# Splitting a SwiGLU weight load between two DMA queues: wa on SyncE's, wb on GpSimd's

## The chip, the cores and the metric

The kernel runs on one Trainium2 chip, on all 8 of its cores, each with its own half of one sequence. The metric is the device time of one execution, in microseconds, of the slowest core. The same program runs on every core.

## The reference

A layer over x of shape (4, 8192, 1024): an attention-like part in the frequency domain, then a mixture of experts, each behind a layer norm and with a residual. Cut to what matters here, the second part:

```python
flat = layernorm(x).reshape(S, 1024)
shared = swiglu(flat @ w_in.T) @ w_out.T            # hidden size 2048
# gates: 2 groups of 4 experts, top 2 of 8 -> w_se[S, 8]
h = swiglu(flat @ w1.T)
routed = sum(h * w_se[:, e:e+1] @ w2[e].T for e in range(8))
out = x + shared + routed
# swiglu(z): a, b = split(z, 2); silu(a) * b
```

So there are two SwiGLU products of the same form (w_in and w1), one product with w_out, and eight with w2[e], all over all tokens.

## The kernel before

Each core owns 4096 tokens. The first third of the time (to about 1468 us) is the frequency-domain part; it writes x1 (the input with the first residual) to device memory, as x1s. On GpSimd's queue it also starts thirteen conversions of the weights to bf16, to wabs (w_in and w1, a and b halves apart, in 16 pieces of 128 hidden columns) and to w2s (w_out as slot 0, the experts as slots 1 to 8). They count up s_cvt.

The second part runs over 4 chunks of 1024 tokens (c = 0 to 3), each a run of stages:

- **Layer norm** (s1_chain, L837 to L863): per tile of 128 tokens a 512 KB load x1t<-x1s on SyncE's queue, statistics on VectorE, a reciprocal root on ScalarE, normalization on VectorE. Two x1t buffers; the load of tile i+2 waits for tile i. In chunk 0 all eight tiles stand at the head of the chunk. For the later chunks tile e is done in expert slot e of the chunk before.
- **Transposes and gates** (L879 to L983): eight transposes on TensorE, evacuated by ScalarE to hiT; small matmuls for the gate logits; then the gating of eight tiles (s1_gate), a chain that goes back and forth between VectorE and ScalarE.
- **The a/b stage**, twice: kind 0 with w_in, kind 1 with w1 (L987 to L1037). 16 groups each, counted on by gidx over the whole kernel, so chunk c has groups 32c to 32c+31. A group loads wa and wb (256 KB each, the two halves of one wab buffer, of which there are two), does 16 matmuls for a (L1013) and 16 for b (L1019), a SiLU on ScalarE (L1026) and a product on VectorE (L1035) into hsT. That product counts sv_sT up, and the load of group gidx waits for sv_sT >= gidx-1, the product of the group two before. Two pairs of PSUM tiles alternate.
- **The shared slot**, between the kinds (L1038 to L1073): acc<-x1s (4 MB, L1042, SyncE's queue) and w2s slot 0 (L1051, GpSimd's queue, two halves of 2 MB), then 8 tiles of 32 matmuls (L1062), each added into acc.
- **Eight expert slots**, behind kind 1 (L1074 to L1108): w2s slot 1+e (L1083, GpSimd's queue, two halves of 2 MB), 8 tiles of 32 matmuls (L1095), each scaled by its gate and added into acc (L1103). w2 has two 4 MB buffers; the load for slot k waits until slot k-2 has been used (st_r).
- **Output** (L1110, L1111): a 4 MB write out<-acc on SyncE's queue. In program order the next chunk's wab loads stand behind it.

Each engine executes its instructions in program order, a waiting DMA issue included. Before the change GpSimd's program in this part holds only the w2 loads (L1051 and L1083) and the two small gate loads at the start; SyncE's holds all others.

Of the kernel before, what the change touches and what calls it, by code (L numbers as in the profile page):

```python
# [17 lines left out]
D = 1024  # L18
# [63 lines left out]
def build_nc(T=4096, TP=4096, CH=1024):  # L82
# [38 lines left out]
    PE, DVE, ACT, SP, PL = nc.tensor, nc.vector, nc.scalar, nc.sync, nc.gpsimd  # L121

    with ExitStack() as glob:
        sem = lambda name: glob.enter_context(nc.semaphore(name))
# [11 lines left out]
        s_cvt = sem("s_cvt")  # L136
# [49 lines left out]
        with ExitStack() as stA:  # L186
# [17 lines left out]
            with ExitStack() as stF:  # L204
# [61 lines left out]
                CVT = 16 * 13  # L266
# [474 lines left out]
        s_ac = sem("s_ac")  # L741
        s_out = sem("s_out")
        s_wg = sem("s_wg")
        s_wab = [sem(f"s_wab{i}") for i in range(2)]
        s_x1t = [sem(f"s_x1t{i}") for i in range(2)]
        s_w2 = [sem(f"s_w2{i}") for i in range(2)]
        st_tb = sem("st_tb")
# [8 lines left out]
        sv_sT = sem("sv_sT")  # L756
# [7 lines left out]
        with ExitStack() as stB:  # L764
# [5 lines left out]
            wab_b = [sbB(f"wab_{i}", [128, 2 * D], BF16) for i in range(2)]  # L770
# [59 lines left out]
            for c in range(NCH):  # L830
# [157 lines left out]
                for kind in range(2):  # L988
                    wa_d, wb_d2 = (wabs_d.ap()[2 * kind], wabs_d.ap()[2 * kind + 1])
                    for hc in range(16):  # L990
                        gidx = (c * 2 + kind) * 16 + hc
                        bi = gidx % 2
                        pa, pb = (ps_a, ps_b) if (gidx % 2 == 0) else (ps_tb, ps_r)
                        sil = sil_b[:, (gidx % 2) * D:(gidx % 2) * D + CH]
                        if gidx == 0:
                            SP.wait_ge(s_cvt, CVT)
                        if gidx >= 2:
                            SP.wait_ge(sv_sT, gidx - 1)
                        SP.dma_start(wab_b[bi][:, 0:D], wa_d[hc]).then_inc(s_wab[bi], 16)
                        SP.dma_start(wab_b[bi][:, D:2 * D], wb_d2[hc]).then_inc(s_wab[bi], 16)  # L1000
                        PE.wait_ge(s_wab[bi], 32 * (gidx // 2 + 1))
                        if gidx >= 2:
                            PE.wait_ge(sv_sT, gidx - 1)
                        if kind == 0 and hc == 0:
                            PE.wait_ge(sc_gl, c + 1)
                        if kind == 0 and hc <= 1:
                            PE.wait_ge(sc_ev, TPC * (c + 1))
                        if kind == 1 and hc <= 1:
                            PE.wait_ge(sv_acc, c * RPC + TPC)
                        WL = min(512, CH)  # L1010
                        for dc in range(8):
                            for h in range(CH // WL):
                                PE.matmul(pa[:, WL * h:WL * (h + 1)],  # L1013
                                          wab_b[bi][:, dc * 128:(dc + 1) * 128],
                                          hiT[:, dc * CH + WL * h: dc * CH + WL * (h + 1)],
                                          start=(dc == 0), stop=(dc == 7))
                        for dc in range(8):
                            for h in range(CH // WL):
                                mi = PE.matmul(pb[:, WL * h:WL * (h + 1)],  # L1019
                                               wab_b[bi][:, D + dc * 128: D + (dc + 1) * 128],  # L1020
                                               hiT[:, dc * CH + WL * h: dc * CH + WL * (h + 1)],
                                               start=(dc == 0), stop=(dc == 7))
                        mi.then_inc(st_ab, 1)
                        n_ab += 1
                        ACT.wait_ge(st_ab, n_ab)
                        ACT.activation(sil, pa[:, 0:CH], ACTF.Silu)  # L1026
                        ACT.drain()
                        ACT.nop().then_inc(sc_sil, 1)  # L1028
                        DVE.wait_ge(sc_sil, n_ab)
                        if hc == 0:  # L1030
                            if kind == 0 and c > 0:
                                DVE.wait_ge(st_r, c * RPC)
                            if kind == 1:
                                DVE.wait_ge(st_r, c * RPC + TPC)
                        DVE.tensor_mul(hsT[:, hc * CH:(hc + 1) * CH], sil, pb[:, 0:CH])  # L1035
                        DVE.drain()
                        DVE.engine_nop().then_inc(sv_sT, 1)  # L1037
                    if kind == 0:  # L1038
                        if c > 0:
                            SP.wait_ge(s_out, 16 * c)  # L1040
                            SP.wait_ge(sv_fin, c)
                        SP.dma_start(acc3, x1r[c], ).then_inc(s_ac, 16)  # L1042
                        kw = c * 9
                        bw = kw % 2
                        if kw == 0:
                            PL.wait_ge(s_cvt, CVT)
                        if kw >= 2:
                            cc, jj = divmod(kw - 2, 9)
                            PL.wait_ge(st_r, cc * RPC + (jj + 1) * TPC)
                        for h2 in range(2):  # L1050
                            PL.dma_start(w2_b[bw][:, h2 * 8 * D:(h2 + 1) * 8 * D],  # L1051
                                         w2s_d.ap()[0, :, h2 * 8 * D:(h2 + 1) * 8 * D]
                                         ).then_inc(s_w2[bw], 16)
                        for i in range(TPC):
                            pr = ps_r if (n_r % 2 == 0) else ps_tb
                            PE.wait_ge(sv_sT, c * 32 + 16)
                            PE.wait_ge(s_w2[bw], 32 * (kw // 2 + 1))
                            if n_r >= 2:
                                PE.wait_ge(sv_acc, n_r - 1)
                            for hc in range(16):  # L1060
                                for h in range(2):
                                    mi = PE.matmul(pr[:, 512 * h:512 * (h + 1)],  # L1062
                                                   hsT[:, hc * CH + i * 128: hc * CH + (i + 1) * 128],
                                                   w2_b[bw][:, hc * D + 512 * h: hc * D + 512 * (h + 1)],
                                                   start=(hc == 0), stop=(hc == 15))
                            mi.then_inc(st_r, 1)
                            n_r += 1
                            DVE.wait_ge(st_r, n_r)
                            DVE.wait_ge(s_ac, 16 * (c + 1))
                            DVE.tensor_add(acc[:, i * D:(i + 1) * D],  # L1070
                                           acc[:, i * D:(i + 1) * D], pr[:, :])
                            DVE.drain()
                            DVE.engine_nop().then_inc(sv_acc, 1)  # L1073
                for e in range(NE):  # L1074
# [3 lines left out]
                    bi = gw % 2  # L1078
# [94 lines left out]
```

## Time and profile before

| | us |
|---|---|
| runs before | 4655.43, 4660.88, 4808.5 |
| median | 4660.88 |
| the profiled execution, its own time | 4654.86 |
| its span on the slowest core | 4653.8 |
| spans of the eight cores | 4635.8 to 4653.8 |
| TensorE matmul busy in the span | 3850.3 (83%) |
| VectorE, ScalarE busy | 1092.1 (23%), 515.4 (11%) |

The times in the rows are microseconds from the start of the span, on the slowest core. Durations in the row of an engine are its busy time; for a DMA issue they are the time of the issuing engine, and the time to landing is given apart. "PE" is TensorE's matmul, "PEld" its weight load, "DVE" VectorE, "ACT" ScalarE, "POOL" GpSimd, "SPq" SyncE's queue. PEclk is the granted clock as a share of full speed. A wait for several things is put down to what came last by the profile.

### The profile page before, as it was taken

How to read it: one execution, taken by the hardware profiler on the slowest of the kernel's cores; microseconds unless marked ns; L12 is line 12 of the kernel's file. 1: busy time of each engine (PE TensorE's matmuls, PEld its weight loads, DVE VectorE, ACT ScalarE, POOL GpSimd, SP SyncE). 2: the span in 40 equal slices, each digit the busy share in tenths (PEclk: the TensorE clock that was granted, in tenths of full speed). 3: DMA queues.
4: the chain of work that ended last, by engine and by line, in shares of the span. 5: the costliest groups of instructions: out<-in, count | busy, mean ns of one | idle time of the engine just before them, and what ended most of it. 6: DMA issues, size and time to landing. Idle time of an engine off the chain costs nothing.

```text
span 4653.8 us, 46478 instructions; the slowest of 8 cores (4635.8 to 4653.8 us)
## 1 busy us (share of the span) xinstructions
PE 3850.3 (83%) x17976; PEld 1710.1 (37%) x17976; DVE 1092.1 (23%) x2177; ACT 515.4 (11%) x789; POOL 54.8 (1%) x106
## 2 busy tenths in 40 slices
PE   3568623149995699999889999969999996999998
PEld 1213201014442344444434444434444443444443
DVE  0150311024453311222221122231122223111111
ACT  1110101024442201000010100011000001010000
POOL 0000000000000000000000000000000000000000
PEclk8769866579997799999889999989999997999999
DMA  5330599981213122121313122133222213220121
GB/s 91 77 122 0 65 118 121 117 122 55 64 55 132 50 89 97 75 89 77 118 55 109 59 82 82 77 121 106 77 77 82 82 73 104 86 100 37 73 92 53
DMA packets 79065, 391.16 MB, mean 84 GB/s; under 512 B 9712, under 2 KB 9712, under 8 KB 67072
## 3 DMA queue, kind: packets, MB, share of 16 engines
q0 software_dynamic: 14240, 220.32, 20.9%
q1 hardware_dynamic: 63616, 167.80, 10.7%
q8 instruction: 146, 2.39, 0.2%
q14 instruction: 71, 0.58, 0.0%
q10 hardware_dynamic: 992, 0.07, 0.0%
HBM read 423.81 MB, written 88.08 MB: 110 GB/s over the span
## 4 chain that ended last, share of the span: by engine, by line
PE 76%; another core or an unknown queue 7%; DMA 6%; DVE 5%; issue 2%; ACT 2%; DVEq 1%; ACTq 0%; POOL 0%; SPq 0%; POOLq 0%
PE ps_r L1095 19%; PE ps_tb L1095 19%; PE ps_a L1013 5%; PE ps_b L1019 4%; PE ps_tb L1013 4%; PE ps_r L1019 4%; PE ps_r L1062 2%; PE ps_kv L355 2%; PE ps_tb L1062 2%; PE ps_id L355 2%; PE ps_id L511 2%; PE ps_q L355 2%; DMA xf<-x 1%; PE ps_tr L555 1%
## 5 line engine op out<-in xcount | busy, mean ns | idle before, releaser
L1095 PE MATMUL ps_r<-w,hsT 128*128 128x512 bf16 x4096 | 908.3, 380 | 11.0 <-DVEq L1037 11.0
L1095 PE MATMUL ps_tb<-w,hsT 128*128 128x512 bf16 x4096 | 904.9, 379 | 0.0
L1095 PEld LDWEIGHTS ps_r<-w,hsT 128*128 128x128 bf16 x4096 | 401.1, 98 | 497.9 <-issue 17.3
L1095 PEld LDWEIGHTS ps_tb<-w,hsT 128*128 128x128 bf16 x4096 | 401.0, 98 | 483.0
L355 PE MATMUL ps_kv<-wtk_b,xT_b 128*128 128x512 bf16 x512 | 133.5, 420 | 308.2 <-ACT xT_b L352 308.2
L1013 PE MATMUL ps_a<-hiT,wab 128*128 128x512 bf16 x1024 | 250.6, 401 | 142.5 <-DMA wab<-wabs 135.0
L1103 DVE SCALAR_TENSOR_TENSOR acc<-ps_tb,wse,acc 128x1024 f32<-128x1024 f32 x128 | 164.3, 1284 | 719.7 <-PE ps_tb L1095 719.7
L1103 DVE SCALAR_TENSOR_TENSOR acc<-ps_r,wse,acc 128x1024 f32<-128x1024 f32 x128 | 164.3, 1284 | 641.6 <-PE ps_r L1095 641.6
L1013 PE MATMUL ps_tb<-hiT,wab 128*128 128x512 bf16 x1024 | 231.4, 379 | 1.6 <-DMA wab<-wabs 1.4
L1019 PE MATMUL ps_r<-hiT,wab 128*128 128x512 bf16 x1024 | 231.5, 379 | 0.0
L1019 PE MATMUL ps_b<-hiT,wab 128*128 128x512 bf16 x1024 | 231.5, 379 | 0.0
L1013 PEld LDWEIGHTS ps_a<-hiT,wab 128*128 128x128 bf16 x1024 | 103.1, 102 | 281.3 <-issue 176.5
L355 PEld LDWEIGHTS ps_kv<-wtk_b,xT_b 128*128 128x128 bf16 x512 | 53.5, 106 | 384.0 <-issue 335.8
L1035 DVE TENSOR_TENSOR hsT<-sil_b,ps_b 128x1024 bf16<-128x1024 bf16 x64 | 78.2, 1222 | 389.1 <-ACTq L1028 387.8
L1035 DVE TENSOR_TENSOR hsT<-sil_b,ps_r 128x1024 bf16<-128x1024 bf16 x64 | 78.2, 1221 | 344.0 <-ACTq L1028 343.3
L1013 PEld LDWEIGHTS ps_tb<-hiT,wab 128*128 128x128 bf16 x1024 | 99.9, 98 | 123.3 <-issue 3.6
L1019 PEld LDWEIGHTS ps_r<-hiT,wab 128*128 128x128 bf16 x1024 | 100.3, 98 | 120.8
L1019 PEld LDWEIGHTS ps_b<-hiT,wab 128*128 128x128 bf16 x1024 | 100.2, 98 | 120.9
L850 ACT ACTIVATE rc<-ag,eps_c 128x1 f32<-128x1 f32 x32 | 9.4, 294 | 1208.9 <-DVEq L847 1208.8
L284 DVE BATCH_NORM_STATS2 stats<-xf 128x6 f32<-128x512 f32 x64 | 44.5, 695 | 412.5 <-DMA xf<-x 352.3
L1026 ACT ACTIVATE sil_b<-ps_a 128x1024 bf16<-128x1024 f32 x64 | 65.5, 1024 | 634.2 <-PE ps_b L1019 634.1
L511 PE MATMUL ps_id<-gm_b,qnT_b 128*128 128x512 bf16 x512 | 128.5, 409 | 1.4 <-ACT qnT_b L499 1.4
(202 smaller groups left out, 2562.4 us busy)
## 6 DMA issues: line engine op xcount, KB each, us to landing
w<-w2s POOLq DMA_DIRECT2D x72, 2048.0 KB, 11.8
wab<-wabs SPq DMA_DIRECT2D x256, 256.0 KB, 2.9
w2s<-w2T POOLq DMA_DIRECT2D x8, 4096.0 KB, 378.6
xf<-xp SPq DMA_DIRECT2D x32, 512.0 KB, 3.4
xf<-x SPq DMA_DIRECT2D x32, 512.0 KB, 4.1
x1s<-x_sb SPq DMA_DIRECT2D x32, 512.0 KB, 5.0
x1t<-x1s SPq DMA_DIRECT2D x32, 512.0 KB, 9.0
acc<-x1s SPq DMA_DIRECT2D x4, 4096.0 KB, 15.2
```

Source lines behind the costliest of these rows:

```text
L284: DVE.bn_stats(stats[:, 0:6], xsrc(g)[:, 0:512])
L355: return PE.matmul(ps[:, 512 * h:512 * (h + 1)], xt[:, dc * 128:(dc + 1) * 128], wt[:, dc * D + 512 * h: dc * D + 512 * (h + 1)], start=(d ...
L511: mi = PE.matmul(ps_id[:, 512 * h:512 * (h + 1)], qnT_b[:, fc * 128:(fc + 1) * 128], gm_b[:, fc * D + 512 * h: fc * D + 512 * (h + 1)], st ...
L555: mi = PE.matmul(ps[:, 512 * h:512 * (h + 1)], xln_all[:, pt * D + dc * 128: pt * D + (dc + 1) * 128], xln_all[:, pt * D + 512 * h: pt * D ...
L850: ACT.activation(rc2[:, 2 * i + 1:2 * i + 2], ag2[:, 2 * i + 1:2 * i + 2], ACTF.Ln, bias=eps_c[:, 0:1])
L1013: PE.matmul(pa[:, WL * h:WL * (h + 1)], wab_b[bi][:, dc * 128:(dc + 1) * 128], hiT[:, dc * CH + WL * h: dc * CH + WL * (h + 1)], start=(dc ...
L1019: mi = PE.matmul(pb[:, WL * h:WL * (h + 1)], wab_b[bi][:, D + dc * 128: D + (dc + 1) * 128], hiT[:, dc * CH + WL * h: dc * CH + WL * (h + 1)],
L1026: ACT.activation(sil, pa[:, 0:CH], ACTF.Silu)
L1035: DVE.tensor_mul(hsT[:, hc * CH:(hc + 1) * CH], sil, pb[:, 0:CH])
L1062: mi = PE.matmul(pr[:, 512 * h:512 * (h + 1)], hsT[:, hc * CH + i * 128: hc * CH + (i + 1) * 128], w2_b[bw][:, hc * D + 512 * h: hc * D + ...
L1095: mi = PE.matmul(pr[:, 512 * h:512 * (h + 1)], hsT[:, hc * CH + i * 128: hc * CH + (i + 1) * 128], w2_b[bi][:, hc * D + 512 * h: hc * D + ...
L1103: DVE.scalar_tensor_tensor(acc[:, i * D:(i + 1) * D], pr[:, :], wse[:, i * NE + e: i * NE + e + 1], acc[:, i * D:(i + 1) * D], ALU.mult, A ...
```

## The change

The wb load of each group is issued by GpSimd instead of SyncE, at the place in program order at which SyncE issued it, so ahead of the w2 loads that follow each kind. It waits for the same product (sv_sT), and for s_cvt once. wa and wb have a semaphore pair each. TensorE waits for wa ahead of the a matmuls and for wb between the a and the b matmuls. Nothing else differs: the same bytes go to the same buffers, and the w2 loads keep their own text.

```diff
-        s_wab = [sem(f"s_wab{i}") for i in range(2)]
+        s_wa = [sem(f"s_wa{i}") for i in range(2)]
+        s_wb = [sem(f"s_wb{i}") for i in range(2)]
@@
                         if gidx == 0:
                             SP.wait_ge(s_cvt, CVT)
+                            PL.wait_ge(s_cvt, CVT)
                         if gidx >= 2:
                             SP.wait_ge(sv_sT, gidx - 1)
-                        SP.dma_start(wab_b[bi][:, 0:D], wa_d[hc]).then_inc(s_wab[bi], 16)
-                        SP.dma_start(wab_b[bi][:, D:2 * D], wb_d2[hc]).then_inc(s_wab[bi], 16)
-                        PE.wait_ge(s_wab[bi], 32 * (gidx // 2 + 1))
+                            PL.wait_ge(sv_sT, gidx - 1)
+                        SP.dma_start(wab_b[bi][:, 0:D], wa_d[hc]).then_inc(s_wa[bi], 16)
+                        PL.dma_start(wab_b[bi][:, D:2 * D], wb_d2[hc]).then_inc(s_wb[bi], 16)
+                        PE.wait_ge(s_wa[bi], 16 * (gidx // 2 + 1))
@@
                                           start=(dc == 0), stop=(dc == 7))
+                        PE.wait_ge(s_wb[bi], 16 * (gidx // 2 + 1))
                         for dc in range(8):
```

## Rows read from the trace of the kernel before

**Rows 1.** Windows: stretch, busy us of each engine (instructions), PEclk, DMA share, GB/s.
```profile
1529.00:1682.00 153.00, 116.18 (x514) 51.18 (x515) 44.62 (x184) 22.45 (x33) 0.00 (x0) 0.87 0.23 79
...
1854.00:2298.00 444.00, 443.80 (x2048) 200.65 (x2047) 99.29 (x96) 5.26 (x17) 7.36 (x14) 1.00 0.19 74
2298.00:2464.00 166.00, 126.86 (x656) 59.95 (x656) 45.87 (x185) 30.45 (x42) 1.05 (x2) 0.85 0.37 126
```

**Rows 2.** Line L1013, its idle time before and what ended it: us, times.
```profile
  DMA wab<-wabs: 136.4, 17
```

**Rows 3.** Timeline, third group of chunk 0, then chunk 1: start, us, instruction [idle before].
```profile
1577.49 5.86 PE L1013 MATMUL ps_a<-hiT,wab 128*128 128x512 bf16 x16 [31.84 <-DMA wab<-wabs]
...
2327.11 6.51 PE L1013 MATMUL ps_a<-hiT,wab 128*128 128x512 bf16 x16 [15.37 <-DMA wab<-wabs]
...
2354.48 1.02 ACT L1026 ACTIVATE sil_b<-ps_a 128x1024 bf16<-128x1024 f32 x1
...
2357.75 0.32 SPq L999 DMA_DIRECT2D wab<-wabs  x1
...
2361.25 6.50 PE L1013 MATMUL ps_a<-hiT,wab 128*128 128x512 bf16 x16 [17.27 <-DMA wab<-wabs]
```

**Rows 4.** Tile w, the two 2 MB loads issued in 2298:2300, beside the output write.
```profile
DMA to landing us min/median/max: 9.8/14.3/18.8
```

**Rows 5.** Timeline, last three groups of kind 1 in chunk 0, and expert 0.
```profile
1840.04 0.32 SPq L999 DMA_DIRECT2D wab<-wabs  x1
...
1840.94 18.07 SPq L837 DMA_DIRECT2D x1t<-x1s  x3
1844.11 3.62 PE L1013 MATMUL ps_tb<-hiT,wab 128*128 128x512 bf16 x16
...
1845.56 1.22 DVE L1035 TENSOR_TENSOR hsT<-sil_b,ps_b 128x1024 bf16<-128x1024 bf16 x1 [5.68 <-ACTq L1028]
...
1853.93 8.75 PE L1095 MATMUL ps_r<-w,hsT 128*128 128x512 bf16 x32 [2.75 <-DVEq L1037]
```

**Rows 6.** Timeline of POOL: w2 issues at the second half's start and chunk 1's.
```profile
1469.68 1.09 POOL L1051 DMA_DIRECT2D w<-w2s  x2
...
2298.34 1.05 POOL L1083 DMA_DIRECT2D w<-w2s  x2 [54.20 <-PE ps_tb L1095]
```

**Rows 7.** Page, DMA issues: wab loads, KB each, median us to landing.
```profile
wab<-wabs SPq DMA_DIRECT2D x256, 256.0 KB, 2.9
```

**Rows 8.** Tile w, the two 2 MB loads issued in 2243:2245, with nothing beside them.
```profile
DMA to landing us min/median/max: 7.6/9.7/11.9
```

**Rows 9.** Page, DMA issues: the acc load of the shared slot.
```profile
acc<-x1s SPq DMA_DIRECT2D x4, 4096.0 KB, 15.2
```

**Rows 10.** Tile w, the two loads issued in 1911:1915, one x1t load beside them.
```profile
DMA to landing us min/median/max: 9.1/11.8/14.5
```

**Rows 11.** Line L1051, its two loads in 1465:1520, x1t and gate loads around them.
```profile
DMA to landing us min/median/max: 11.6/14.9/18.3
```

**Rows 12.** Timeline, first tile of the shared slot in chunk 1.
```profile
2464.37 7.07 PE L1062 MATMUL ps_r<-w,hsT 128*128 128x512 bf16 x32 [2.97 <-DVEq L1037]
```

**Rows 13.** Timeline, layer-norm chains of chunk 0: the first, the sixth, the last.
```profile
1475.53 0.69 DVE L842 BATCH_NORM_STATS2 st<-x1t 128x6 f32<-128x512 f32 x1 [0.17 <-issue]
...
1507.60 0.69 DVE L842 BATCH_NORM_STATS2 st<-x1t 128x6 f32<-128x512 f32 x1 [0.17 <-issue]
...
1514.86 0.69 DVE L842 BATCH_NORM_STATS2 st<-x1t 128x6 f32<-128x512 f32 x1 [0.47 <-DMA x1t<-x1s]
```

**Rows 14.** Line L837, x1t loads issued in 1500:1512.
```profile
DMA to landing us min/median/max: 3.2/3.7/4.2
```

**Rows 15.** Tile acc, the last output write, issued in 4640:4645.
```profile
DMA to landing us min/median/max: 11.7/11.7/11.7
```

**Rows 16.** Page, DMA queues, POOL's and SP's: packets, MB, share of 16 engines.
```profile
q0 software_dynamic: 14240, 220.32, 20.9%
q1 hardware_dynamic: 63616, 167.80, 10.7%
```

## The prediction

> **What bounds the kernel now.** I read the table by stages first. The second half works in four chunks of 1024 tokens. In the eight-expert stretch TensorE is busy 443.8 of 444 us [rows 1], so nothing there can be won by moving a load. Loose are the stretches that begin a chunk: 116.2 busy of 153 us in chunk 0 and 126.9 of 166 us in chunk 1 [rows 1]. Then the waits of the a/b matmuls: 17 waits for a wab transfer, 136.4 us together [rows 2]. The timeline puts seven of them at chunk starts: 31.84 us in chunk 0, 15.37 and 17.27 us in chunk 1 [rows 3], and such a pair within 1.5 us of these in chunks 2 and 3 each, about 130.5 us in all. Some 6 us are left for all the other groups: in steady state the wab loads are hidden.
>
> The reader has to see what the long waits hang on. In chunk 1 the third group's wab load is issued at 2357.75, once L1035 has made hsT, and the SiLU before it at 2354.48 stands behind the gating of eight tiles in ACT's order [rows 3]. The load lands 3 us later and TensorE starts at 2361.25. That wait is named DMA, but its length is set by the gating chain. The 15.37 us before it are a real transfer wait: the loads sat behind the 4 MB output write on SP's queue while POOL's queue moved 4 MB of w2 [rows 3, 4].
>
> **Steady state.** Call T the moment at which hsT releases a wab buffer. SP issues wa at T=1840.04 for 0.32 us, and wb behind it; TensorE starts that group at T+4.07 (1844.11), its b half 3.45 us later, at T+7.5; the stage behind the last group starts at 1853.93, T+13.9 [rows 5]. The change takes the second issue out of the way of the first half and gives wb until T+7.5. On POOL an issue takes 0.53 us, two 1.05 to 1.09 [rows 6]. For 256 KB from POOL's queue the trace has no row. Bounds: the 2.9 us landing of SP's own wab loads [rows 7], and the 7.6 us of a first 2 MB on POOL's queue, whose second 2 MB lands 4.8 us later [rows 8]; by that slope 256 KB take about 3.4 us. So wb lands at T+3.9, between T+3.4 and T+8.1, against T+7.5: hidden. Gain: about 0.6 us at each of four restarts behind the gating chain and half of the 6 us of small waits, together 5 us (0 to 8).
>
> **What moves on POOL's queue.** This is where the cost is. POOL runs its instructions in order, and wb loads now stand before w2 loads in it. The shared expert's w2 (L1051) stands behind the 16 wb issues of kind 0, expert 0's (L1083) behind the 16 of kind 1, and each wb issue waits for hsT. A w2 load that ran a slot ahead (chunk 1's expert 0 went out at 2298.34, when the chunk began; chunk 0's shared one at 1469.68, before the chunk's first matmul [rows 6]) now goes out at T of the last group, behind its wb issue: first half at T+0.53, second at T+1.06, and TensorE needs both at T+13.9. Behind the delayed w2 stand the next kind's wb loads, which have the 55 us of the shared slot, and expert 1's w2, which has expert 0's: nothing for these. Experts 2 to 7 keep their places.
>
> Alone, the second half lands 11.9 us after its issue [rows 8], at T+13.0: 0.9 us to spare. But at the end of kind 0, SP issues the 4 MB acc load in the same microsecond; alone it takes 15.2 us [rows 9]. The nearest row for 4 MB beside 4 MB is chunk 1's start, w2 with the output write: 18.8 us [rows 4]. So w2 lands at T+19.9 and the stall is 6.0 us in each of four chunks, 24.0 us. Bounds: none, if w2 goes as if alone, and 10.6 us each (42 us) if the acc load, 15.2 less some 3.7 us of latency, goes wholly first.
>
> At the end of kind 1 two x1t loads (1 MB) go out beside expert 0's w2 [rows 5], in chunks 0 to 2. With one such load beside it the second half took 14.5 us [rows 10], T+15.6 and a stall of 1.7 us; with more than 1 MB around it 18.3 us [rows 11], T+19.4 and 5.5 us. I take 3.0 us, three times, 9.0 us (0 to 16.5). Chunk 3 has no such loads: zero, with 0.9 us of cover. The x1t loads may come later too; their layer-norm falls into a slot in which DVE mostly waits.
>
> The longer pause costs clock. Behind a pause of 2.97 us the next 32 matmuls took 7.07 us [rows 12], behind one of 2.75 us 8.75 us [rows 5]; over the eight such places the mean is 0.8 us above the fast case. Behind the seven long pauses the first 16 matmuls took 4.9 to 6.5 us (three of them are in [rows 3]) against 3.62 at full clock [rows 5], 2.4 us lost on the mean, at the lower level of the granted clock, 1.2 GHz. I charge 1.6 us more for each pause of 9 us (6.4 us) and 1.0 us for each of 6 us (3.0 us).
>
> **What gets better at the start of chunk 0.** POOL now issues two wb loads there and then waits; the 8 MB of w2 from 1469.68 on are gone. They crowded the eight x1t loads: the first layer-norm chain began at 1475.53, the last at 1514.86, though free chains take 7.26 us for two steps (1507.60 to 1514.86) [rows 13] and a free x1t load lands in 3.2 to 4.2 us [rows 14]. With 3.7 us a step the last starts at 1475.53+7x3.7=1501.4, 13.5 us earlier (12.5 to 15). Transposes, gate matmuls and gating follow it in order and nothing else holds them, so all 13.5 us count.
>
> **What looks like a gain and is none.** At the start of chunks 1 to 3 the wb loads go out a slot early and no w2 competes with the output write. The write alone takes 11.7 us [rows 15], so wa lands near 2312, when the gate matmuls end, and the 15.37 us wait goes. But groups 32 and 33 then only finish sooner, and TensorE waits for 2357.75 all the same, some 30 us instead of 17. Value: zero, three times.
>
> **The sum:** -13.5 - 5.0 + 24.0 + 9.0 + 6.4 + 3.0 = +23.9 us. The profiled execution took 4654.9 us by its own time (span 4653.8), which gives 4679 us. The median of the runs shown, 4660.9, is 6 us above the profiled one, the lowest is 4655.4; I keep 4679.
>
> **Rivals.** *w2 gets through first* (20%). If POOL's queue has most of the DMA engines' time, w2 lands near T+15.6 in both places, as beside one x1t load [rows 10]: seven stalls of 1.7 us, 12 us, against 18.5 gained: 4648 us, faster than before. It decides at a stall of about 2.5 us, a landing of T+16.4. For it: POOL's queue moves 15 KB a packet and SP's 2.6 [rows 16], so a turn each would favour it. Against it: the 18.8 us [rows 4], taken beside just such traffic. The Trainium skill, "DMA: Bandwidth & Descriptors", section "Queues, rings and completion order", says that each DMA engine takes turns between queues packet by packet. By that rule this rival would hold, and chunk 1's row disagrees at least in part.
>
> *Everything adds* (15%): the acc load goes ahead of w2, and x1t as in the crowded row: 42+16.5 us of stall and 13 of clock, less 13.5: 4713 us.
>
> *The chunk-start waits are gained after all* (4%): three times 15 us less than the forecast, 4634 us. Against it: the load at 2357.75 is released by the end of the gating chain [rows 3].
>
> *POOL issues late* (2%). If wb landed after T+7.5, each microsecond would cost about 120 us over 120 groups; 0.8 us beyond it makes the kernel 2% slower, near 4775 us. Against it: issues of 0.53 us [rows 6], and DVE idle for 5.68 us before L1035 [rows 5], so POOL is not held off. The Trainium skill, "SBUF — State Buffer", section "SBUF: two separate sides", warns that a DVE operation in a two-port mode keeps GpSimd from writing descriptors. By it issues would stretch while DVE works; no issue row here is longer, so the trace does not bear it out.
>
> **How the numbers follow.** The forecast has 57%, other small shifts 2%. The range 4644 to 4714 holds the forecast's own bounds and the first two rivals; the other two lie outside. 2% is 93 us, about what a measurement of this kernel can tell from no change. All cases but the last lie within it: faster 1%, same 96%, slower 3%.
>
> **What would show it.** Right: a new wait of the first L1062 matmul for w of about 6 us in each chunk, one of 2 to 5 us before the first L1095 in chunks 0 to 2 and none in chunk 3; the gating of chunk 0 some 13 us earlier; the first wab wait of chunks 1 to 3 near zero and the second near 30 us; L1051 issued 15 us before its use. Wrong: w2 landing in under 15 us beside the acc load; waits of L1019 for wab; or the second chunk-start wait staying at 17 us.

## The result and the profile after

The changed kernel takes 4696.8 us (median) against 4662.9 us for the kernel before in the same comparison: ratio 1.0073, 95% interval 1.0059 to 1.0087, about 34 us slower. That is inside the 2% in which the forecast put it with 96%, and within its range of 4644 to 4714, above the 4679 that it named.

In the profiled execution of the changed kernel the four cores of one die ran at a lower granted clock and took longer, as happens in some executions of either kernel, so its rows below are from cores 4 and 5 of the other die and stand against the same cores of the kernel before. Core 5 went from 4652.9 to 4692.9 us, core 4 from 4644.3 to 4668.6. The lines of the changed kernel are numbered a little higher: its a matmuls are L1016, its b matmuls L1023, the shared slot L1066, the experts L1099, the wb issue L1003, the product L1039/L1041.

First what TensorE waited for on core 5, before and after (line, who waited for whom, us in total, times, longest):

```profile
PE ps_a L1013 <- DMA wab<-wabs: 134.3, 12, 31.5
PE ps_tb L879 <- ACT hiT L888: 39.4, 12, 33.7
PE ps_r L1062 <- DVEq L1037: 11.8, 4, 3.0
PE ps_r L1095 <- DVEq L1037: 11.0, 4, 2.7
PE ps_tb L1013 <- DMA wab<-wabs: 2.4, 3, 1.2
```

```profile
PE ps_a L1016 <- DMA wab<-wabs: 128.3, 7, 30.9
PE ps_r L1066 <- DMA w<-w2s: 39.5, 4, 10.3
PE ps_r L1099 <- DMA w<-w2s: 31.1, 4, 9.8
PE ps_tb L880 <- ACT hiT L889: 27.5, 12, 22.1
```

Two waits for w2 are new, one ahead of the shared slot (L1066) and one ahead of expert 0 (L1099). They take the place of the 11.8 and 11.0 us for which TensorE waited for the last product anyway, so the stalls added are 27.7 and 20.1 us. The transposes of chunk 0 wait 11.9 us less, and the small wab waits went: 136.7 became 128.5 us, and all but 0.2 us of that are the seven at chunk starts.

The end of kind 0 in chunk 0, core 5 of the changed kernel, timeline (to be set beside [rows 5, 12]):

```profile
1653.09 0.32 SPq L1002 DMA_DIRECT2D wab<-wabs  x1
1653.46 1.16 SPq L1046 DMA_DIRECT2D acc<-x1s  x1
1653.55 0.54 POOL L1003 DMA_DIRECT2D wab<-wabs  x1 [6.37 <-DVEq L1041]
...
1654.08 1.06 POOL L1055 DMA_DIRECT2D w<-w2s  x2
...
1674.37 7.89 PE L1066 MATMUL ps_r<-w,hsT 128*128 128x512 bf16 x24 [9.91 <-DMA w<-w2s]
```

The order is the one in the program: the last wb, then w2, the acc load beside it, and the first matmul of the slot 21.3 us after SyncE's queue saw the product. The landing of the shared w2, all eight halves on this core (min, median, max; to be set beside [rows 4]):

```profile
DMA to landing us min/median/max: 11.8/16.4/19.7
```

The start of chunk 1, core 5, before and after (the same places as in [rows 3]):

```profile
2321.36 6.07 PE L1013 MATMUL ps_a<-hiT,wab 128*128 128x512 bf16 x16 [15.32 <-DMA wab<-wabs]
2355.55 6.05 PE L1013 MATMUL ps_a<-hiT,wab 128*128 128x512 bf16 x16 [17.75 <-DMA wab<-wabs]
```

```profile
2316.26 6.07 PE L1016 MATMUL ps_a<-hiT,wab 128*128 128x512 bf16 x16 [4.01 <-DMA wab<-wabs]
2360.98 5.90 PE L1016 MATMUL ps_a<-hiT,wab 128*128 128x512 bf16 x16 [28.29 <-DMA wab<-wabs]
```

The first wait fell from 15.3 to 4.0 us, the second rose from 17.8 to 28.3: 33.1 us together before, 32.3 after. The wait moved and was not gained.

### The profile page after: what moved, and what is told of

Same layout as the page of the kernel before. It is cut to its first block, busy times and chain, and to the rows that moved or that the text cites. A ratio compares the mean times of both kernels' runs of the same rounds, so it can differ in the third digit from the quotient of the medians.

```text
span 4897.5 us, 46733 instructions; the slowest of 8 cores (4667.2 to 4897.5 us)
## 1 busy us (share of the span) xinstructions
PE 4060.3 (83%) x17976; PEld 1759.0 (36%) x17976; DVE 1091.7 (22%) x2177; ACT 515.6 (11%) x789; POOL 123.3 (3%) x234
## 3 DMA queue, kind: packets, MB, share of 16 engines
q0 software_dynamic: 24480, 253.88, 21.6%
## 4 chain that ended last, share of the span: by engine, by line
PE 76%; DMA 7%; another core or an unknown queue 6%; DVE 5%; issue 2%; ACT 1%; DVEq 1%; POOL 0%; ACTq 0%; POOLq 0%; SPq 0%
PE ps_r L1099 20%; PE ps_tb L1099 20%; PE ps_a L1016 4%; PE ps_tb L1016 4%; PE ps_b L1023 4%; PE ps_r L1023 4%; DMA w<-w2s 3%; PE ps_r L1066 3%; PE ps_tb L1066 2%; PE ps_kv L355 2%; PE ps_id L355 2%; PE ps_id L511 2%; PE ps_q L355 2%; DMA xf<-x 1%
## 5 line engine op out<-in xcount | busy, mean ns | idle before, releaser
L1099 PE MATMUL ps_r<-w,hsT 128*128 128x512 bf16 x4096 | 991.5, 405 | 30.0 <-DMA w<-w2s 27.2
L1099 PE MATMUL ps_tb<-w,hsT 128*128 128x512 bf16 x4096 | 984.5, 403 | 0.0
L1099 PEld LDWEIGHTS ps_r<-w,hsT 128*128 128x128 bf16 x4096 | 420.6, 103 | 580.1 <-issue 297.4
L1099 PEld LDWEIGHTS ps_tb<-w,hsT 128*128 128x128 bf16 x4096 | 419.2, 102 | 543.7 <-issue 259.6
L1016 PE MATMUL ps_a<-hiT,wab 128*128 128x512 bf16 x1024 | 260.7, 413 | 134.4 <-DMA wab<-wabs 126.8
L1023 PE MATMUL ps_b<-hiT,wab 128*128 128x512 bf16 x1024 | 242.8, 392 | 0.0
L1016 PE MATMUL ps_tb<-hiT,wab 128*128 128x512 bf16 x1024 | 242.8, 392 | 0.0
L1023 PE MATMUL ps_r<-hiT,wab 128*128 128x512 bf16 x1024 | 242.3, 392 | 0.4 <-DMA wab<-wabs 0.4
L1016 PEld LDWEIGHTS ps_a<-hiT,wab 128*128 128x128 bf16 x1024 | 105.9, 104 | 279.0 <-issue 197.2
L1039 DVE TENSOR_TENSOR hsT<-sil_b,ps_b 128x1024 bf16<-128x1024 bf16 x64 | 78.2, 1221 | 402.7 <-ACTq L1032 401.5
L1066 PE MATMUL ps_r<-w,hsT 128*128 128x512 bf16 x512 | 127.8, 414 | 42.4 <-DMA w<-w2s 42.4
L1039 DVE TENSOR_TENSOR hsT<-sil_b,ps_r 128x1024 bf16<-128x1024 bf16 x64 | 78.2, 1221 | 363.6 <-ACTq L1032 362.9
L1023 PEld LDWEIGHTS ps_b<-hiT,wab 128*128 128x128 bf16 x1024 | 102.8, 100 | 129.4 <-issue 36.9
L1016 PEld LDWEIGHTS ps_tb<-hiT,wab 128*128 128x128 bf16 x1024 | 102.3, 100 | 130.7 <-issue 40.5
L1023 PEld LDWEIGHTS ps_r<-hiT,wab 128*128 128x128 bf16 x1024 | 102.7, 100 | 129.7 <-issue 36.6
```

The source lines that it names most:

```text
L1016: PE.matmul(pa[:, WL * h:WL * (h + 1)], wab_b[bi][:, dc * 128:(dc + 1) * 128], hiT[:, dc * CH + WL * h: dc * CH + WL * (h + 1)], start=(dc ...
L1023: mi = PE.matmul(pb[:, WL * h:WL * (h + 1)], wab_b[bi][:, D + dc * 128: D + (dc + 1) * 128], hiT[:, dc * CH + WL * h: dc * CH + WL * (h + 1)],
L1066: mi = PE.matmul(pr[:, 512 * h:512 * (h + 1)], hsT[:, hc * CH + i * 128: hc * CH + (i + 1) * 128], w2_b[bw][:, hc * D + 512 * h: hc * D + ...
L1099: mi = PE.matmul(pr[:, 512 * h:512 * (h + 1)], hsT[:, hc * CH + i * 128: hc * CH + (i + 1) * 128], w2_b[bi][:, hc * D + 512 * h: hc * D + ...
```

## The experiments

The theory on test: the loss comes from the order on GpSimd's queue, w2 behind the wb loads. The main rival: 256 KB loads issued by GpSimd cost by themselves. Two further questions came out of the result: what holds the chunk start, and why expert 0's w2 came later than forecast. All ratios are to the kernel before in the same comparison. Each edit is against the changed kernel unless it says otherwise; a function w2_issue(k, halves) stands for the wait and the issues of L1051/L1083 (L1055/L1087 in the changed kernel) for slot k, and where it is called for a slot, the issues of that slot at their old place are taken out. The cuts of the code show the main lines only.

**The w2 order undone, wb left on GpSimd**

```diff
+                if c == 0:
+                    PL.wait_ge(s_cvt, CVT)
+                w2_issue(0, (0, 1))
+                w2_issue(1, (0, 1))
                 for kind in range(2):
```

> The changed kernel with one part undone: the shared expert's and expert 0's w2 loads stand ahead of all wb loads of the chunk in GpSimd's order again; wb stays on GpSimd's queue. Order theory (the loss comes from w2 issued late behind wb): both new w2 waits, about 10 and 5 to 10 us a chunk, shrink to the 3 us that hsT gives anyway, the crowd on the x1t loads at the start of chunk 0 comes back (35 us wait of the transposes instead of 22), ratio to before 0.998 to 1.001, some 4655 us. Rival (256 KB loads from GpSimd's queue are what costs, in steady state or by contention): the w2 waits matter little, the ratio stays at 1.004 to 1.008.

Ratio 0.9979 (0.9967 to 0.9991). On the slowest core:

```profile
PE ps_a L1031 <- DMA wab<-wabs: 129.0, 7, 30.8
PE ps_tb L880 <- ACT hiT L889: 41.2, 12, 35.5
...
PE ps_r L1072 <- DVEq L1056: 11.8, 4, 3.0
PE ps_r L1106 <- DVEq L1056: 11.0, 4, 2.8
```

The w2 waits are gone, the waits for the last product are back at the 11.8 and 11.0 us of before, and so is the 35 us wait of chunk 0's transposes. The whole loss went with the order, and the kernel is some 9 us faster than before, just beyond the 0.998 to 1.001 that was expected. The rival falls.

**The late w2 alone, added to the kernel before**

```diff
+                        PL.wait_ge(sv_sT, c * 32 + 14)   # ahead of L1051
+                    if e == 0:
+                        PL.wait_ge(sv_sT, c * 32 + 30)   # ahead of L1083
```

> The kernel before with one cause alone added: both weight halves stay on SyncE's queue, but the shared expert's w2 load waits for the product of group 13 of kind 0 and expert 0's for that of group 13 of kind 1, which is when the changed kernel issues them. Order theory: nearly the whole loss without any wb load on GpSimd: w2 waits of 9 to 10 us and of 4 to 10 us, chunk 0's start 13 us earlier, ratio 1.007 to 1.009. Rival (the wb loads cost by themselves): ratio under 1.003.

Ratio 1.0057 (1.0008 to 1.0107, a wide interval). Its middle lies below the 1.007 that the theory expects and above the 1.003 of the rival, and the interval holds both, so the time decides nothing here. The profile says more; core 5, no wb load on GpSimd's queue in it:

```profile
PE ps_tb L879 <- ACT hiT L888: 27.0, 12, 21.3
PE ps_r L1098 <- DMA w<-w2s: 22.4, 3, 9.0
PE ps_r L1063 <- DMA w<-w2s: 21.8, 3, 8.6
PE ps_tb L1013 <- DMA wab<-wabs: 9.4, 6, 6.8
```

Both w2 waits are there, in three chunks of four each, and chunk 0's transposes are early: the late w2 makes these waits without any wb load in GpSimd's queue. They are smaller, 27 us added in all against 48 in the changed kernel. A part went elsewhere: in chunk 1 the last wab load of kind 0 came late beside w2, TensorE waited 6.81 us for it and then none for w2, and all wab waits together grew from 136.7 to 146.6 us, where the changed kernel has 128.5.

**The acc load held back until w2 has landed**

```diff
+                        SP.wait_ge(s_w2[(c * 9) % 2], 32 * (c * 9 // 2 + 1))
                         SP.dma_start(acc3, x1r[c], ).then_inc(s_ac, 16)
```

> The changed kernel with the acc load of the shared slot held back until the shared w2 has landed. If the 4 MB of acc beside it is what makes w2 take 19.6 us instead of 12, the wait before the first L1066 matmul falls from about 10 to about 3 us, minus some 2 us a chunk because the first addition now waits for acc; 4697-20 = 4677 us, ratio 1.003. If w2 is slow for another reason (neighbour core, small packets of wab), the wait stays above 8 us and the ratio at 1.007 or more.

Ratio 1.0038 (1.0024 to 1.0053): 16 of the 34 us are back. On the slowest core the first matmul of the shared slot now waits 5.1 us and less, 17.2 us in four (17 to 24 us on all eight cores, where cores 4 to 7 of the changed kernel had 36 to 44), and a small wait for the late acc follows it:

```profile
1659.17 8.36 PE L1067 MATMUL ps_r<-w,hsT 128*128 128x512 bf16 x32 [5.10 <-DMA w<-w2s]
...
1675.68 7.07 PE L1067 MATMUL ps_r<-w,hsT 128*128 128x512 bf16 x32 [1.25 <-DVEq L1078]
```

The acc load makes most of the stretch, as the forecast took it from [rows 4]. Not all: w2's last half lands here after at most 14.7 to 16.8 us, by core, against 11.9 us with nothing beside it [rows 8].

**The w2 loads in halves inside the a/b stages**

```diff
                         PL.dma_start(wab_b[bi][:, D:2 * D], wb_d2[hc]).then_inc(s_wb[bi], 16)
+                        if hc == 4:
+                            w2_issue(kind, (0,))
+                        if hc == 9:
+                            w2_issue(kind, (1,))
```

> The changed kernel with the w2 loads issued in two halves inside each a/b stage, behind the wb loads of groups 4 and 9, so some 75 and 40 us ahead of use, and still not at the start of chunk 0. Order theory: no w2 wait at either slot, the 13 us of chunk 0's start are kept, and some 5 us of small wab waits: 4655-18 = 4637 us, ratio 0.996. If a wb load behind 2 MB on the same queue comes late, a few L1023 waits of 1 to 3 us appear, eight at most, ratio up to 0.999. Rival (GpSimd's wb loads cost by themselves): ratio above 1.002.

Ratio 0.9988 (0.9970 to 1.0006): no w2 wait and the transposes of chunk 0 early, but not the 18 us. Against the run with w2 first, the 13 us of chunk 0 are given back later. Chunk 2 on core 7 shows where; the last line is the same place on core 7 of the run with w2 first:

```profile
3143.28 3.61 PE L1031 MATMUL ps_tb<-hiT,wab 128*128 128x512 bf16 x16 [0.31 <-DMA wab<-wabs]
3165.00 3.61 PE L1031 MATMUL ps_a<-hiT,wab 128*128 128x512 bf16 x16 [0.84 <-DMA wab<-wabs]
3223.57 8.75 PE L1072 MATMUL ps_r<-w,hsT 128*128 128x512 bf16 x32 [2.97 <-DVEq L1056]
```

```profile
3230.74 7.07 PE L1072 MATMUL ps_r<-w,hsT 128*128 128x512 bf16 x32 [2.96 <-DVEq L1056]
```

With w2 beside them the wa loads miss their slot by up to 1.9 us on this core, two or three times a chunk; all wab waits together are 137.5 us against 129.7 on the same core with w2 first. Behind the eight waits for the last product, 2.75 to 3.00 us long in both runs, the first 32 matmuls took 69.3 us together here and 61.4 there, part of them at the lower clock. These two make 16 of the 19 us that core 7 needs more than with w2 first from the first expert matmul to the last. On core 2 it is 9.5 and 1.4 of 13 us. Why the same pause is followed by 8.75 us here and by 7.07 there is open.

**The split wait alone**

Both loads on SyncE's queue, as before; a semaphore pair each, and TensorE waits for wb only between the a and the b matmuls.

> The kernel before with the second part of the change alone: wa and wb have semaphores of their own and TensorE waits for wb only ahead of the b matmuls; both loads stay on SyncE's queue. If the small wab waits of the kernel before (some 6 us in all) come from wb landing last, this gives 2 to 5 us, ratio 0.999, and the new kernel's 9 us gain over before that was seen with the w2 loads put first is mostly this. If the gain needs the second queue, the ratio is 1.000.

Ratio 0.9969 (0.9940 to 0.9999, only just clear of 1), the fastest runs 4636 against 4646.7 us: some 10 us, as much as the run with w2 first gained. So that gain needs no second queue. The waits of the a matmuls, core 2 of the kernel before and of this one:

```profile
  DMA wab<-wabs: 138.3, 17
```

```profile
  DMA wab<-wabs: 133.6, 12
```

Five waits and 4.7 us are gone. The rest shows as less idle time between matmuls that wait for nothing in the profile, 181.3 us before and 168.0 after at this line; on this core the two make 18 us, and its span fell by 17.1. Which restart gained it was not followed.

**Expert 1's w2 held back**

```diff
+                    if e == 1:
+                        PL.wait_ge(st_r, c * RPC + TPC + 1)
```

> The changed kernel with expert 1's w2 load held back until expert 0's first tile is done, so that each core asks for 4 MB instead of 8 MB at the end of kind 1. Neighbour theory (the core of a pair that comes some 10 us later meets the other core's 8 MB and waits 9 to 10 us before its first L1099 matmul where the earlier one waits 5 to 6): the later core's wait falls to 5 to 6 us, four waits together from 31 to about 22 us, kernel some 8 us faster than the changed one, ratio to before 1.005. Rival (a core's own traffic sets it, its queue is served in order, so expert 1's load cannot hold up expert 0's): the two kinds of core keep 21 and 31 us, ratio 1.007.

> The changed kernel with expert 1's w2 load held back, once more, for an interval. Neighbour theory: waits before the first L1101 matmul of 5 to 7 us on both cores of a pair where the later one had 8 to 10, so some 5 to 8 us off the slowest core, ratio 1.0055 to 1.0065 instead of 1.0073. If the wait that the later core loses there comes back elsewhere, the ratio stays at 1.007.

The first time left the ratio open (1.0123, 0.9928 to 1.0318); the second gave 1.0075 (1.0059 to 1.0091), no gain. The waits did move. In the changed kernel core 5 came to the end of kind 1 in chunk 0 some 11 us later than core 4, each counted from its own first instruction, and waited 9.76 us for expert 0's w2; with expert 1's held back, the first such wait on core 5 is

```profile
1843.60 8.36 PE L1101 MATMUL ps_r<-w,hsT 128*128 128x512 bf16 x32 [6.32 <-DMA w<-w2s]
```

and the four together fell from 31.1 to 24.1 us, while those of core 4 stayed (21.3, 21.6). Cores 6 and 7 do alike: core 7 had 32.2 us and core 6 22.0, now 29.0 and 24.8. I take cores 4 and 5, 6 and 7 and so on as pairs because the waits say so: with the acc load held back, which leaves this wait as it was, it is 31.2 and 23.8 us on cores 0 and 1, and on the next three pairs 22.2 and 30.0, 30.7 and 23.5, 34.7 and 20.9. One core of each pair loses most of its excess when both ask for less, and the other gains nothing by its own smaller load. That fits a later core whose w2 meets the other core's 8 MB; it is not shown, because the profile counts each core's time from its own start and so does not say when the two meet. But on core 5 the waits for the shared w2 rose from 39.5 to 44.2 us, on core 7 from 44.1 to 49.4, and the time stayed. Why they rose is open.

**What holds the chunk start: the gating spread out, loads as before**

Against the kernel before, the gating of tile i moves behind group 2i+1 of kind 0:

```diff
-                for i in range(TPC):
-                    s1_gate(i)
-                g_done[c] = ctr["g"]
@@
                         DVE.engine_nop().then_inc(sv_sT, 1)
+                        if kind == 0 and hc % 2 == 1:
+                            s1_gate(hc // 2)
+                        if kind == 0 and hc == 15:
+                            g_done[c] = ctr["g"]
```

> The kernel before with the gating of the eight tiles taken from the head of the chunk and put behind groups 1, 3, ... 15 of kind 0, one tile each, in VectorE's and ScalarE's order; loads untouched. Gating theory (the wait of the third group at each chunk start, named DMA, is set by the gating chain): the 31.8 us wait of chunk 0 and the 17 us waits of chunks 1 to 3 go, the 15 to 16 us waits of the first group stay, 70 to 95 us faster, ratio 0.980 to 0.985. Rival (those waits are the transfers' own): they stay, ratio 0.998 to 1.002.

> The kernel before with the gating spread over the groups of kind 0, once more, for an interval: 70 us faster if the one time seen (4580.7) holds, ratio 0.985; the spread gating with the loads split and placed had 0.974, so the loads' part in it would be about 0.011, some 50 us, against nothing in the kernel with the gating in one block.

The first time gave one time to go by, 4580.7 us; the second gave a ratio of 0.9857 (0.9840 to 0.9875), 66 us. On its slowest core the wab waits of the a matmuls that write ps_a, all but 0.8 us of the wab waits:

```profile
PE ps_a L1009 <- DMA wab<-wabs: 77.1, 36, 16.6
```

and the start of chunk 1:

```profile
2291.67 5.35 PE L1009 MATMUL ps_a<-hiT,wab 128*128 128x512 bf16 x16 [16.23 <-DMA wab<-wabs]
...
2308.01 3.61 PE L1009 MATMUL ps_a<-hiT,wab 128*128 128x512 bf16 x16 [0.63 <-DMA wab<-wabs]
```

The first group still waits 16 us behind the output write; the third, which waited 17 us in chunks 1 to 3 before, waits 0.63. The wait that the profile names after a transfer was the gating chain.

**Both: gating spread and loads split, w2 placed**

The gating as above; the shared w2 ahead of the wb loads in chunks 1 to 3, otherwise in halves behind groups 4 and 9.

> The changed kernel with the gating spread as above, the shared expert's w2 ahead of the wb loads in chunks 1 to 3 and in halves behind groups 4 and 9 in chunk 0, expert 0's in halves behind groups 4 and 9 of kind 1. If the change's earlier loads at the chunk start were worth nothing only because gating came behind them, they now count: the first wait of chunks 1 to 3 falls from 15 us to about 4, three times 12 us, and with the 13 us of chunk 0's start this is 40 to 50 us faster than the spread gating alone, ratio to before 0.970 to 0.975. If they are worth nothing here too, the ratio equals that of the spread gating alone.

Ratio 0.9737 (0.9695 to 0.9779), 4526.6 us at the fastest, the fastest kernel here: 1.2% below the spread gating alone, over two different comparisons. The chunk-start wait is now worth something:

```profile
PE ps_tb L880 <- ACT hiT L889: 27.9, 12, 22.0
PE ps_a L1030 <- DMA wab<-wabs: 13.6, 8, 3.9
```

**The w2 loads put into the gating time**

The gating stays in one block. Shared w2 ahead of the wb loads in chunks 1 to 3; and behind the wb load of the chunk's second group:

```diff
+                        if kind == 0 and hc == 1:
+                            if c == 0:
+                                PL.wait_ge(sc_gl, 1)
+                                w2_issue(0, (0, 1))
+                            w2_issue(1, (0, 1))
```

> The changed kernel with its w2 loads put where TensorE waits for the gating chain anyway: the shared expert's ahead of the wb loads in chunks 1 to 3; expert 0's behind the wb loads of the chunk's first two groups; in chunk 0 both there, after the gate logits. Order theory, with all terms found so far: no w2 wait (9 to 10 us gained as with the w2 loads put first), the x1t loads of chunk 0 free (13 us more), no w2 traffic beside the a/b groups, so none of the small wab waits and none of the clock loss that the middle placement had: ratio 0.995, some 22 us below before. Rival (the middle placement did not lose its expected gain to w2 beside the a/b loads but chunk 0's early start gives nothing): ratio 0.998.

Ratio 0.9952 (0.9931 to 0.9973), 22 us below before, as expected of all terms together. Four 2 MB loads now lie where TensorE waits for gating:

```profile
1507.57 2.09 POOL L996 DMA_DIRECT2D w<-w2s  x4 [45.33 <-ACT glog L984]
1552.66 0.54 POOL L1016 DMA_DIRECT2D wab<-wabs  x1 [42.99 <-DVEq L1059]
```

## Why the prediction was right, and where it was off

The forecast was +23.9 us by the profiled execution; measured are about +34. Term by term on cores 4 and 5:

| term | forecast | core 5 | core 4 |
|---|---|---|---|
| chunk 0's start | -13.5 | -11.6 | -13.4 |
| small wab waits, restarts | -5.0 | -8.2 | -5.9 |
| shared w2, four chunks | +24.0 | +27.7 | +24.6 |
| expert 0's w2 | +9.0 | +20.1 | +10.3 |
| what is left (forecast: clock) | +9.4 | +8.9 | +6.9 |
| frequency-domain part (same code) | 0 | +3.1 | +1.8 |
| sum | +23.9 | +40 | +24 |

The first row is the time from the first layer-norm chain to the first a matmul (51.65 before and 40.03 us after on core 5, 54.9 and 41.5 on core 4), the next three are differences of waits. What is left of the difference of the spans is the clock term: on core 5 the first 32 matmuls behind the eight waits took 74.6 us together, 8.55 to 9.97 each, and 66.0 before, 7.07 to 10.02 each. That is 8.5 of the 8.9 us.

**Steady state: right.** wb from GpSimd's queue landed after 3.1 us in the median of all 128 on core 5 (3.4 expected), and TensorE waited for it once, 0.2 us.

**The queue order: right, and the step that carries the result.** Undoing it took all of the loss away, and adding it alone to the kernel before brought the waits, though not their full size.

**The shared w2: right, the term 15% low on core 5.** The 18.8 us to the landing of the second half [rows 4] became 19.0 to 19.7, and GpSimd issued 0.46 us after SyncE on the same product (1653.55 against 1653.09), which the sum had at zero. That the acc load beside it makes more than half of the wait is shown by holding it back.

**Expert 0's w2: mechanism right, size wrong on the core that counts.** The step that failed is "I take 3.0 us, three times". It holds on core 4 (10.3 us in all) and is less than half on core 5 (20.1). The sum was made from one core's rows, and it counted only that core's own traffic beside w2. The account that fits is that of the two cores of a pair, whose later one finds the earlier one's 8 MB under way. What speaks for it is that each of the two pairs has one core at 21 to 22 us and one at 31 to 32, that holding expert 1's load back closed most of that gap, and that on core 5 the DMA engines moved 320 GB/s from 1842 to 1852 us, with w2 nearly alone in its own queues, where a w2 load with nothing beside it moved 401 GB/s in the kernel before (core 6, 2245 to 2253 us). That the two loads overlap in time is not shown. First the landing of expert 0's and expert 1's w2 on core 4 and then on core 5, at the end of kind 1 in chunk 0 (for core 5 three of the four loads are in the stretch):

```profile
DMA to landing us min/median/max: 10.0/17.1/27.8
```

```profile
DMA to landing us min/median/max: 13.7/19.2/24.5
```

The very first half takes 3.7 us longer on core 5. The kernel's time is that of the slowest core, so these 11 us (20.1 against 9.0) are the largest miss of the table; the others are 1 to 4 us each, and go both ways. That chunk 3 would be free was nearly so: 4.01 us of wait on core 5 against 2.75 before.

**Chunk 0's start: right**, 11.6 to 13.4 of 13.5 us; core 5's 11.6 lies just under the 12.5 given as the lower bound.

**The chunk starts are no gain: right**, and the most instructive part. 33.1 us in two waits became 32.3. With the gating spread, the same early loads and the missing w2 traffic were worth something: from 0.9857 to 0.9737 (56 us) the three first waits of chunks 1 to 3 fell from 49.1 to 9.9 us on the slowest core each, the other wab waits from 28.8 to 11.8, and the transposes of chunk 0 wait 14 us less. These make 70 us; where 14 of them were lost again was not followed.

**Rivals.** *w2 gets through first* did not come: its condition was a landing of about 15 us. The Trainium skill, "DMA: Bandwidth & Descriptors", section "Queues, rings and completion order", has each DMA engine take turns packet by packet, and the prediction held the 18.8 us of [rows 4] to speak against that. It does not. With w2 and the acc load both under way on core 5 (1661 to 1671 us), GpSimd's queue (q0) and SyncE's (q1) moved one packet for one (packets, MB, share):

```profile
q0 software_dynamic: 150, 2.20, 75.2%
q1 hardware_dynamic: 154, 0.63, 21.6%
```

In chunk 1 of the kernel before it was 171 to 165 (2304 to 2314 us). So the turns came and w2 had 78% of the bytes, but the two together moved 283 GB/s, where w2 alone moved 401 and the acc load alone 404 (with acc held back, 1666 to 1672 us of core 6). The rival failed on the total; w2 landed after 19.6 us, and the acc load after 27 to 30. Why the total falls is open. *Everything adds* did not come either; its 4713 us also left out the 5.0 us gain of the steady state, with which it would be 4708. *POOL issues late* did not come: the 128 wb issues on core 5 took 0.536 to 0.572 us each. Only ten of them fell beside a VectorE instruction, layer-norm statistics or a product, and these took 0.536 to 0.543 us. The lock-out that the Trainium skill, "SBUF — State Buffer", section "SBUF: two separate sides", warns of did not show in them, but ten issues beside two kinds of instruction test it little.

## What to carry to other kernels

Moving a load to another queue moves everything behind it in that engine's program too: look first at what was running ahead there, because a load that ran a slot ahead loses its lead to any wait put before it. A wait named after a transfer can be set by whatever releases the transfer's buffer; follow the release, and ask whether an earlier load would only wait longer at the next step. Where all cores load at the same points of the program, read the landing times of several cores, and price the path of the slower one.

## What the runs showed of the hardware that was not expected

- Two queues took turns packet for packet (150 to 154, of 15 and 4 KB), and together moved 283 GB/s where either alone moved 401 to 404.
- The two cores of a pair did not fare alike: the first half of expert 0's w2 landed after 10.0 us on core 4 and 13.7 us on core 5. Halving the burst (expert 1's load held back) took 7 us off core 5's four waits and nothing off core 4's.
- A pause of 2.97 us was followed by 32 matmuls in 7.07 us at one place and in 8.75 us at another; over the eight of them two cores of one run (w2 in halves) differed by 6 us, 63.0 against 69.3.
- GpSimd's queue issued 0.46 us after SyncE's on the same product, each time looked at.
- w2 traffic of 2 MB halves beside the a/b groups is enough to make 256 KB wa loads come up to 1.9 us late (core 7).
- A wait split in two on one queue, between the two matmul blocks that need the halves, was worth 0.3% (0.9969, 0.9940 to 0.9999) without moving any load, while the whole change with its second queue lost 0.7%.
